# Attention and a routed feed-forward layer: the second norm in another form, scores ahead of values, one group's preparation earlier

## The chip, the cores and the metric

One core of one Trainium2 chip runs the kernel. The metric is the device time in microseconds of one execution, as the median of several runs. TensorE is called PE here, VectorE DVE, ScalarE ACT, GpSimd POOL and SyncE SP, as the profile's rows have them.

## What is computed

For each of 64 sequences of 128 tokens of width 128, in float32:

```
q      = layernorm(x) @ Wq.T + bq          # 128 x 128
k, v   = ctx @ Wk.T, ctx @ Wv.T + bv       # 77 x 128
x      = x + softmax(q k.T / sqrt(128)) v @ Wo.T + bo
n      = layernorm(x)
expert = argmax(n @ Wg)                    # one of 8 for each token
y      = x + geglu(n; w1s, w2s, w3s) + geglu(n; W1[expert], W2[expert], W3[expert])
geglu(n; a, b, c) = (gelu(n @ a) * (n @ b)) @ c      # inner width 512
```

## The kernel before

The program has two halves. The first goes over 16 groups of four sequences: attention, the second norm, the choice of the expert, the token's place in its expert's list, and the shared geglu. Each token's row (sum so far, second norm, its number) is written to lists in device memory by indirect DMAs from GpSimd. The second half goes over 41 tiles of these lists with the weights of one expert each, and scatters the results to the output. The change touches only the first half.

Every engine has its instructions in an order written out by hand, and waits on counting semaphores. The first half is a start for groups 0 and 1, and then rounds `i` = 2 to 15. Round `i` works on the scores and values of group `i`, on the attention output and second norm of group `a = i - 1`, on the down projection of the shared part of group `i - 3`, and prepares group `i + 1`. The shared up projection is cut into "chunks" of six matmuls of 512 columns: three for the gate, three for the up half (`up(n)`, lines 1098 to 1114). `QUOTA` (line 44) gives four chunks to each of rounds 2 to 11 and three to each of rounds 12 to 15.

PE's order (lines 1149 to 1203). At the start: keys, transposes, values and scores of groups 0 and 1, a small matmul into the counting bank (line 1170), then the transposes of the second norm of group 0 (`transpose_n2(0)`, line 1095), the transposes of group 1's probabilities (line 1074), the counts of group 0 (`rank` and `finish_count`, line 1129 is the helper of both), and group 2's transposes (`transpose_in`, line 1032) and keys (`keys`, line 1039). In a round: one chunk, attention output (`attend`, line 1086), a chunk, values (line 1057), a chunk, the rank counts, scores (line 1066), a chunk, half of a down projection (line 1123), transposes of norm 2, of the probabilities, the other half, the end of the counts, and transposes and keys of the next group.

What waits for what, as far as the steps need it:
- `values(i)` writes the PSUM pair `xy`, from which VectorE still reads the attention output of the group before: it waits for `residual` and `att_logits` (lines 688 to 709, semaphore `xy_read`).
- `scores(i)` waits for the evacuated keys, inputs and the probabilities of the group before.
- The gate half of `up(n)` waits for gelu `n - 1` on ScalarE (line 569), its up half for `inner(n - 1)` on VectorE (line 783). The first chunk of a group also waits for `low` (line 773), which splits the transposed second norm in two parts, after ScalarE's `evac_hi` (line 587).
- ScalarE's order in a round (lines 607 to 621): keys, inputs, two gelus, values, a gelu, a table load, exponentials (line 578), `evac_hi`, probabilities, the last gelu. The first `evac_hi(0)` stands ahead of the probabilities of group 1.
- VectorE's order in a round (lines 831 to 854): inner, residual, logits, statistics for norm 2, inner, choice of the expert, statistics for norm 1, inner, maxima of the scores (line 751), `norm2(a)` (line 744), positions (lines 764 to 769), reciprocals, low, accumulate, inner.
- GpSimd's order in a round (lines 497 to 510): four indirect DMAs of an earlier group (line 483), `rstd2(i - 1)` (lines 460, 463), the split of a weight half in two parts (lines 453 and 455, as soon as its load has landed), `rstd1` and `norm1` of group `i + 2` (lines 407 to 426). `norm2(a)` waits for `rstd2(a)`.
- SP issues the context of group `i + 2` when `values(i)` are done, and behind it the weight half that GpSimd splits next (lines 299 to 308).

`norm2` subtracts the mean and multiplies by the inverse deviation, row by row of four, both as per-partition scalars:

```
nc.vector.tensor_scalar(staged(g)[:, j, D:2 * D], res[:, g * G + j, :], st2[g % 2][:, j, 1:2],
                        rs2[g % 2][:, j:j + 1], ALU.subtract, ALU.mult)
```

Of the kernel before, what the change touches and what calls it, by code (L numbers as in the profile page):

```python
# [11 lines left out]
ALU = mybir.AluOpType  # L12
# [3 lines left out]
P = 128  # L16
B, K, D = 64, 77, 128
G = 4
# [66 lines left out]
def xattn_moe(nc, x, ctx_t, keys_in, values_in, w1s, w2s, w3s, W1, W2, W3, out):  # L85
# [5 lines left out]
    with ExitStack() as stack:  # L91
# [158 lines left out]
        def staged(g):  # L250
            return stage[g % STAGES][:, :].rearrange("p (g c) -> p g c", g=G)
# [277 lines left out]
        def _(act):  # L529
# [11 lines left out]
            def evac_keys(g):  # L541
                act.wait_ge(T.kT_ps, g + 1)
                if g >= 1:
                    act.wait_ge(T.scores_ps, g)
                nc.scalar.copy(kT[:, :].rearrange("p (g c) -> p g c", g=G)[:, :, 0:K],
                               xy[:, 0:G * K].rearrange("p (g c) -> p g c", g=G)).then_inc(T.kT_sb, 1)

            def evac_x(g):
                act.wait_ge(T.xnT_ps, g + 1)
                if g >= 1:  # L550
                    act.wait_ge(T.scores_ps, g)
                nc.scalar.copy(xnT[:, :], bank[0][:, :]).then_inc(T.xnT_sb, 1)
# [18 lines left out]
            def exponentials(g):  # L571
                act.wait_ge(T.nmax_ready, g + 1)
                act.wait_ge(T.lgx_ready, g + 1)
                if g >= 1:
                    act.wait_ge(T.prT_ps, g)
                    act.wait_ge(T.xy_read, g)
                for j in range(G):
                    last = nc.scalar.activation(pr[:, j * SC:j * SC + K], score_bank(g)[:, j * KC:j * KC + K],
                                                ACT.Exp, bias=nmx[:, j:j + 1], scale=1.0,
                                                accum_out=pr[:, j * SC + K:j * SC + SC])  # L580
                last.then_inc(T.exp_done, 1)

            def evac_hi(g):
                act.wait_ge(T.n2T_ps, g + 1)
                if g >= 2:
                    act.wait_ge(T.up_ps, NK * (g - 1))
                nc.scalar.copy(shi[g % 2], bank[7]).then_inc(T.hi_ready, 1)

            def evac_probs(g):
                act.wait_ge(T.prT_ps, g + 1)  # L590
                if g >= 1:
                    act.wait_ge(T.att_ps, g)
                nc.scalar.copy(prT[0:SC, :], score_bank(g)[0:SC, :]).then_inc(T.prT_sb, 1)
# [8 lines left out]
            evac_x(1)  # L602
            evac_values(1)
            exponentials(1)
            evac_hi(0)
            evac_probs(1)
            for i in range(2, NG):
                a = i - 1
                evac_keys(i)
                evac_x(i)  # L610
                for n in chunks(i)[0:2]:
                    gelu(n)
                evac_values(i)
                for n in chunks(i)[2:3]:
                    gelu(n)
                nc.scalar.activation(warm[:, :], ones_f[:, :], ACT.Exp)
                exponentials(i)
                evac_hi(a)
                evac_probs(i)
                for n in chunks(i)[3:]:  # L620
                    gelu(n)
# [57 lines left out]
        def _(dve):  # L679
# [59 lines left out]
            def norm2(g):  # L739
                dve.wait_ge(T.rstd2, g + 1)  # L740
                if g >= STAGES:
                    dve.wait_ge(listed[g % STAGES], G * 16 * laps(g - STAGES, STAGES))
                for j in range(G):
                    last = nc.vector.tensor_scalar(staged(g)[:, j, D:2 * D], res[:, g * G + j, :], st2[g % 2][:, j, 1:2],
                                                   rs2[g % 2][:, j:j + 1], ALU.subtract, ALU.mult)
                last.then_inc(T.n2_ready, 1)

            def maxima(g):
# [266 lines left out]
        def _(pe):  # L1015
# [11 lines left out]
            def transpose_in(g):  # L1027
                pe.wait_ge(T.xn_ready, g + 1)
                if g >= 1:
                    pe.wait_ge(T.xnT_sb, g)  # L1030
                for j in range(G):
                    last = tr(bank[0][:, j * P:(j + 1) * P], b4(xn[g % 2][:, :])[:, j, :], ident)
                last.then_inc(T.xnT_ps, 1)

            def keys(g):
                pe.wait_ge(cx_loaded[g % 2], 16 * laps(g, 2))
                if g >= 1:
                    pe.wait_ge(T.v_sb, g)
                mm(xy[:, 0:G * K], fold_k[:, :], cxT[g % 2][:, :], start=True, stop=True).then_inc(T.kT_ps, 1)

            def values(g):
                if g == 1:
                    for j in range(G):
                        at = j % 2 * VC
                        last = mm(bank[2 + j // 2][0:K, at:at + VC], cxT[g % 2][:, j * K:(j + 1) * K], fold_v[:, :],
                                  start=True, stop=True)
                    last.then_inc(T.v_ps, 1)
                    return
                pe.wait_ge(T.kT_sb, g + 1)
                if g >= 1:  # L1050
                    pe.wait_ge(T.xy_read, g)
                    pe.wait_ge(T.res_ready, g)
                if g >= 2:
                    pe.wait_ge(T.lo_ready, g - 1)
                for j in range(G):
                    at = j // 2 * 512 + j % 2 * VC
                    last = mm(xy[0:K, at:at + VC], cxT[g % 2][:, j * K:(j + 1) * K], fold_v[:, :], start=True, stop=True)
                last.then_inc(T.v_ps, 1)
# [11 lines left out]
            def transpose_probs(g):  # L1070
                pe.wait_ge(T.exp_done, g + 1)
                pe.wait_ge(T.lgx_ready, g + 1)
                for j in range(G):
                    last = tr(score_bank(g)[0:SC, j * P:(j + 1) * P], pr[:, j * SC:(j + 1) * SC], ident)
                last.then_inc(T.prT_ps, 1)
# [14 lines left out]
            def transpose_n2(g):  # L1090
                pe.wait_ge(T.n2_ready, g + 1)
                if g + 1 < NG:
                    pe.wait_ge(T.v_sb, g + 2)
                for j in range(G):
                    last = tr(bank[7][:, j * P:(j + 1) * P], staged(g)[:, j, D:2 * D], ident)
                last.then_inc(T.n2T_ps, 1)

            def up(n):
                s, k = divmod(n, NK)
                if n == 0:  # L1100
                    pe.wait_ge(T.v_sb, 2)
                    pe.wait_ge(T.wsplit_lo, 2)
                    pe.wait_ge(T.w3s_loaded, 16)
                if k == 0:
                    pe.wait_ge(T.lo_ready, s + 1)
                for w, done in ((0, T.gate_ps), (1, T.up_ps)):
                    if n >= 1:
                        pe.wait_ge((T.gelu_done, T.inner_ready)[w], n)
                    base = E * 4 * F + w * 2 * F + k * P
                    hi, lo = w12[:, base:base + P], w12[:, base + F:base + F + P]  # L1110
                    dst = bank[2 + w][:, :]
                    mm(dst, hi, shi[s % 2], start=True, stop=False)  # L1112
                    mm(dst, hi, slo[s % 2], start=False, stop=False)  # L1113
                    mm(dst, lo, shi[s % 2], start=False, stop=True).then_inc(done, 1)  # L1114
# [26 lines left out]
            def finish_count(g):  # L1141
# [27 lines left out]
            pe.wait_ge(T.consts, 3)  # L1169
            mm(bank[5][:, 0:G * E], ones_b[:, :], start_b[:, :, :].rearrange("p g e -> p (g e)"), start=True, stop=True,  # L1170
               skip_group_check=True)
            transpose_n2(0)
            transpose_probs(1)
            rank(0)
            finish_count(0)
            transpose_in(2)
            keys(2)

            for i in range(2, NG):
                a, d = i - 1, i - 3  # L1180
                down_now = 0 <= d < NG - LATE
                for n in chunks(i)[0:1]:
                    up(n)
                attend(a)
                for n in chunks(i)[1:2]:
                    up(n)
                values(i)
                for n in chunks(i)[2:3]:
                    up(n)
                rank(a)  # L1190
                scores(i)
                for n in chunks(i)[3:]:
                    up(n)
                if down_now:
                    down(d, 0)
                transpose_n2(a)
                transpose_probs(i)
                if down_now:
                    down(d, 1)
                finish_count(a)  # L1200
                if i + 1 < NG:
                    transpose_in(i + 1)
                    keys(i + 1)
# [142 lines left out]
```

## Time and profile before

| what | value |
|---|---|
| runs | 467.23 us median of 3 (467.19 to 468.31) |
| profiled execution | 465.41 us, its span 463.6 us |
| busy share of the span | PE 91%, PE's weight loads 82%, VectorE 63%, ScalarE 57%, GpSimd 53% |
| start until round 2's first chunk | 0 to 29.1 us |
| rounds 2 to 15 | 29.1 to about 232 us; a round of four chunks takes 14.6 us |
| norm1 of group 2 on GpSimd | 16.90 to 18.66 us |
| context load of group 2 issued | 12.04 us |
| logits of group 0 on VectorE (line 705) | end at 19.74 us |
| norm2 of group 0, of group 1 | 3.98 us from 20.85; 2.52 us from 38.99 |
| the routed half | from about 264 us on |

The span of the profiled execution runs from the program's first instruction to its last; the execution's own time has 1.8 us around it. A row of the timeline merges instructions of one kind that follow each other, `x4` says how many, and the brackets say how long the engine was idle before and who ended it. PE's ends are modelled, so the distance from start to start is the better measure of its pace.

### The profile page before, as it was taken

How to read it: one execution, taken by the hardware profiler on the slowest of the kernel's cores; microseconds unless marked ns; L12 is line 12 of the kernel's file. 1: busy time of each engine (PE TensorE's matmuls, PEld its weight loads, DVE VectorE, ACT ScalarE, POOL GpSimd, SP SyncE). 2: the span in 40 equal slices, each digit the busy share in tenths (PEclk: the TensorE clock that was granted, in tenths of full speed). 3: DMA queues.
4: the chain of work that ended last, by engine and by line, in shares of the span. 5: the costliest groups of instructions: out<-in, count | busy, mean ns of one | idle time of the engine just before them, and what ended most of it. 6: DMA issues, size and time to landing. Idle time of an engine off the chain costs nothing. (4 is left out here: it accounts for less than half of the span.)

```text
span 463.6 us, 10177 instructions
## 1 busy us (share of the span) xinstructions
PE 422.5 (91%) x3116; PEld 378.9 (82%) x3116; DVE 291.3 (63%) x818; ACT 265.5 (57%) x475; POOL 247.5 (53%) x388
## 2 busy tenths in 40 slices
PE   5577999999999999999798799999999999999982
PEld 5465888888888888788576689999999999999862
DVE  2757875676755776556668267567667667667532
ACT  2436565665656656565632367667677677677520
POOL 6876478766777778666762014434434434433510
PEclk9969999999999999999999899999999999999997
DMA  7122221233222432182214503223233223221015
GB/s 244 51 69 83 83 90 50 83 94 106 64 67 80 106 106 60 69 234 77 81 58 138 159 13 95 62 86 87 67 83 91 60 82 91 65 77 35 24 31 158
DMA packets 35963, 40.13 MB, mean 87 GB/s; under 512 B 4038, under 2 KB 29384, under 8 KB 35920
## 3 DMA queue, kind: packets, MB, share of 16 engines
q1 hardware_dynamic: 30144, 26.49, 21.3%
q0 software_dynamic: 5344, 12.63, 7.6%
q10 hardware_dynamic: 432, 0.48, 0.4%
q8 instruction: 21, 0.34, 0.3%
q14 instruction: 22, 0.18, 0.1%
HBM read 24.60 MB, written 15.44 MB: 86 GB/s over the span
## 5 line engine op out<-in xcount | busy, mean ns | idle before, releaser
L521 POOL DMA_INDIRECT y<-row_buf,res x61 | 59.3, 973 | 96.5 <-DVE row_buf L961 86.9
L633 ACT CAST w_t<-w 128x1024 fp32r x82 | 85.3, 1044 | 14.6 <-issue 5.8
L483 POOL DMA_INDIRECT token_rows<-stage,pos x64 | 64.2, 1004 | 25.4 <-issue 23.2
L1240 PE MATMUL bank<-xh,w_t 128*128 128x256 f32 x240 | 72.1, 300 | 1.1 <-DVE sg L942 1.1
L641 ACT ACTIVATE sge<-bank 128x512 f32<-128x512 f32 x71 | 42.4, 598 | 48.9 <-PE bank L1242 46.6
L783 DVE TENSOR_TENSOR sg<-sge,bank 128x512 f32<-128x512 f32 x64 | 43.6, 682 | 41.4 <-ACT sge L569 20.3
L1242 PE MATMUL bank<-xh,w_t 128*128 128x256 f32 x240 | 67.0, 279 | 0.0
L1241 PE MATMUL bank<-xl,w_t 128*128 128x256 f32 x240 | 67.0, 279 | 0.0
L1112 PE MATMUL bank<-parts_s,w 128*128 128x512 f32 x128 | 58.7, 458 | 7.9 <-ACT sge L569 7.4
L569 ACT ACTIVATE sge<-bank 128x512 f32<-128x512 f32 x64 | 38.5, 601 | 45.2 <-PE bank L1114 43.7
L942 DVE TENSOR_TENSOR sg<-sge,bank 128x512 f32<-128x512 f32 x60 | 41.1, 686 | 33.8 <-ACT sge L641 33.7
L1123 PE MATMUL bank<-w,sg 128*128 128x128 f32 x480 | 58.7, 275 | 0.8 <-DVE sg L783 0.8
L1123 PEld LDWEIGHTS bank<-w,sg 128*128 128x128 f32 x480 | 56.8, 192 | 2.5 <-DVE sg L783 1.6
L1113 PE MATMUL bank<-parts_s,w 128*128 128x512 f32 x128 | 51.5, 402 | 0.0
L1114 PE MATMUL bank<-parts_s,w 128*128 128x512 f32 x128 | 51.5, 402 | 0.0
L1240 PEld LDWEIGHTS bank<-xh,w_t 128*128 128x128 f32 x240 | 45.3, 189 | 2.0 <-issue 1.3
L1241 PEld LDWEIGHTS bank<-xl,w_t 128*128 128x128 f32 x240 | 45.4, 189 | 0.0
L1242 PEld LDWEIGHTS bank<-xh,w_t 128*128 128x128 f32 x240 | 45.3, 189 | 0.0
L1272 PE MATMUL bank<-res,sg 128*128 128x128 f32 x328 | 43.4, 275 | 0.9 <-DVE sg L955 0.8
L1272 PEld LDWEIGHTS bank<-res,sg 128*128 128x128 f32 x328 | 40.6, 191 | 2.6 <-DVE sg L955 1.5
L1112 PEld LDWEIGHTS bank<-parts_s,w 128*128 128x128 f32 x128 | 24.9, 194 | 21.5 <-ACT sge L569 7.3
L936 DVE COPY res<-w 128x512 f32 x41 | 18.2, 443 | 22.4 <-issue 17.1
(187 smaller groups left out, 858.0 us busy)
## 6 DMA issues: line engine op xcount, KB each, us to landing
res<-token_rows SPq DMA_DIRECT2D x30, 257.0 KB, 2.9
res<-x SPq DMA_DIRECT2D x16, 256.0 KB, 4.2
raw<-L_ffn_W SPq DMA_DIRECT2D x16, 256.0 KB, 3.9
cxT<-ctx_t SPq DMA_DIRECT2D x16, 154.0 KB, 3.2
res<-token_rows SPq DMA_DIRECT2D x11, 128.5 KB
token_rows<-padding SPq DMA_DIRECT2D x10, 128.5 KB, 3.0
token_rows<-stage,pos POOLq DMA_INDIRECT x64, 2.8
y<-row_buf,res POOLq DMA_INDIRECT x61, 2.7
```

The source lines that it names most:

```text
L483: nc.gpsimd.indirect_dma_start(rows, bass.IndirectOffsetOnAxis(ap=pos[g % 4][:, j:j + 1], axis=0), stage[g % STAGES][:, j * ROW:(j + 1) * ...
L521: nc.gpsimd.indirect_dma_start(out_rows, bass.IndirectOffsetOnAxis(ap=row_in[t.slot][:, j, 2 * D:ROW].bitcast(I32), axis=0), row_out[t.slo ...
L633: nc.scalar.copy(w12_t[t.slot % 2][:, w * 2 * F:(w + 1) * 2 * F], w12[:, bass.ds(e * (4 * F) + w * 2 * F, 2 * F)].bitcast(F32)).then_inc(T ...
L783: nc.vector.tensor_tensor(into[:, k * 512:(k + 1) * 512], sge[n % 2][:, :], bank[3][:, :], ALU.mult).then_inc(T.inner_ready, 1)
L1112: mm(dst, hi, shi[s % 2], start=True, stop=False)
L1113: mm(dst, hi, slo[s % 2], start=False, stop=False)
L1114: mm(dst, lo, shi[s % 2], start=False, stop=True).then_inc(done, 1)
L1123: last = mm(bank[1][:, j * D:(j + 1) * D], sg[g % 2][:, k * 512 + j * P:k * 512 + (j + 1) * P], w3[:, (E * NK + k) * D:(E * NK + k + 1) * ...
L1240: mm(dst, hi, xh[q][:, :], start=True, stop=False)
L1241: mm(dst, hi, xl[q][:, :], start=False, stop=False)
L1242: last = mm(dst, lo, xh[q][:, :], start=False, stop=True)
L1272: last = mm(bank[5 + j][:, 0:D], gg[t.slot % 2][:, k * wide + j * P:k * wide + (j + 1) * P], w3_t[t.slot % 2][:, k * D:(k + 1) * D], start ...
```

## The change

Three edits. The four instructions of `norm2` become `scalar_tensor_tensor`, with the inverse deviation as a second tensor, one column repeated 128 times; the result is the same. In every round PE issues `scores(i)` right behind the second chunk and ahead of `values(i)`, where it stood behind the third chunk and the rank counts. At the start PE issues group 2's transposes and keys, and then the transposes of group 1's probabilities, ahead of the transposes of norm 2 of group 0; keys of group 2 get two more waits, for `residual(0)` and `att_logits(0)`, which still read `xy`. ScalarE evacuates in the same new order.

```diff
--- before.py
+++ after.py
@@ -602,12 +602,15 @@
             evac_x(1)
             evac_values(1)
             exponentials(1)
+            evac_keys(2)
+            evac_x(2)
+            evac_probs(1)
             evac_hi(0)
-            evac_probs(1)
             for i in range(2, NG):
                 a = i - 1
-                evac_keys(i)
-                evac_x(i)
+                if i > 2:
+                    evac_keys(i)
+                    evac_x(i)
                 for n in chunks(i)[0:2]:
                     gelu(n)
                 evac_values(i)
@@ -741,8 +744,10 @@
                 if g >= STAGES:
                     dve.wait_ge(listed[g % STAGES], G * 16 * laps(g - STAGES, STAGES))
                 for j in range(G):
-                    last = nc.vector.tensor_scalar(staged(g)[:, j, D:2 * D], res[:, g * G + j, :], st2[g % 2][:, j, 1:2],
-                                                   rs2[g % 2][:, j:j + 1], ALU.subtract, ALU.mult)
+                    last = nc.vector.scalar_tensor_tensor(staged(g)[:, j, D:2 * D], res[:, g * G + j, :],
+                                                          st2[g % 2][:, j, 1:2],
+                                                          rs2[g % 2][:, j:j + 1].to_broadcast([P, D]),
+                                                          ALU.subtract, ALU.mult)
                 last.then_inc(T.n2_ready, 1)
 
             def maxima(g):
@@ -1169,12 +1174,14 @@
             pe.wait_ge(T.consts, 3)
             mm(bank[5][:, 0:G * E], ones_b[:, :], start_b[:, :, :].rearrange("p g e -> p (g e)"), start=True, stop=True,
                skip_group_check=True)
+            transpose_in(2)
+            pe.wait_ge(T.res_ready, 1)
+            pe.wait_ge(T.xy_read, 1)
+            keys(2)
+            transpose_probs(1)
             transpose_n2(0)
-            transpose_probs(1)
             rank(0)
             finish_count(0)
-            transpose_in(2)
-            keys(2)
 
             for i in range(2, NG):
                 a, d = i - 1, i - 3
@@ -1184,11 +1191,11 @@
                 attend(a)
                 for n in chunks(i)[1:2]:
                     up(n)
+                scores(i)
                 values(i)
                 for n in chunks(i)[2:3]:
                     up(n)
                 rank(a)
-                scores(i)
                 for n in chunks(i)[3:]:
                     up(n)
                 if down_now:
```

## Rows read from the trace of the kernel before

**Rows 1.** Busy time by stage: stretch, length, engines' busy time (instructions), clock, DMA, GB/s

```profile
25.10:28.50 3.40, 2.84 (x20) 2.59 (x20) 2.30 (x10) 1.17 (x2) 1.90 (x2) 0.50 0.55 154
28.50:31.90 3.40, 3.40 (x10) 2.56 (x9) 0.04 (x1) 2.09 (x3) 2.91 (x8) 0.50 0.02 5
104.10:118.70 14.60, 14.36 (x103) 12.33 (x103) 9.67 (x32) 8.98 (x20) 10.41 (x19) 1.00 0.29 84
```

The engines stand in the order PE, PE's weight loads, VectorE, ScalarE, GpSimd.

**Rows 2.** PE's waits over the span: total us, times, longest

```profile
PE xy L1095 <- DVE stage L744: 9.0, 3, 5.6
...
PE xy L1057 <- DVEq L709: 4.3, 14, 0.5
```

**Rows 3.** Timeline of PE at the start: start us, length us, engine, line

```profile
24.89 1.12 PE L1095 MATMUL xy<-identwg,stage 128*128 128x128 f32 x4 [5.62 <-DVE stage L744]
...
27.50 0.21 PE L1129 MATMUL bank<-oh,rest 128*128 128x32 bf16 x1 [0.56 <-DVE at_row L764]
...
27.63 1.09 PE L1032 MATMUL bank<-identwg,row_buf 128*128 128x128 f32 x4
...
29.11 1.07 PE L1112 MATMUL bank<-parts_s,w 128*128 128x512 f32 x1
...
32.01 1.09 PE L1086 MATMUL xy<-vb,prT 78*128 78x136 f32 x8
32.85 0.49 PE L1112 MATMUL bank<-parts_s,w 128*128 128x512 f32 x1
```

**Rows 4.** Timeline of VectorE and GpSimd at norm2(0)

```profile
20.85 3.98 DVE L744 TENSOR_SCALAR stage<-res,st,rs 128x128 f32<-128x128 f32 x4 [0.31 <-POOL rs L463]
...
20.91 0.60 POOL L453 CAST w<-raw 128x512 fp32r<-128x512 f32 x1
```

**Rows 5.** Timeline of PE in a middle round

```profile
92.80 0.40 PE L1113 MATMUL bank<-parts_s,w 128*128 128x512 f32 x1
93.04 0.39 PE L1114 MATMUL bank<-parts_s,w 128*128 128x512 f32 x1
93.67 1.12 PE L1057 MATMUL xy<-fold_v,cxT 128*77 128x136 f32 x8 [0.24 <-DVEq L709]
94.54 0.49 PE L1112 MATMUL bank<-parts_s,w 128*128 128x512 f32 x1
...
96.19 1.10 PE L1066 MATMUL bank<-kT,row_buf 128*128 128x85 f32 x8
97.08 0.47 PE L1112 MATMUL bank<-parts_s,w 128*128 128x512 f32 x1
```

**Rows 6.** Timeline of VectorE and PE in round 13 and at the last norm2

```profile
199.94 1.11 DVE L744 TENSOR_SCALAR stage<-res,st,rs 128x128 f32<-128x128 f32 x4
...
201.10 0.66 PE L1095 MATMUL xy<-identwg,stage 128*128 128x128 f32 x4
...
239.72 1.25 DVE L744 TENSOR_SCALAR stage<-res,st,rs 128x128 f32<-128x128 f32 x4 [0.44 <-POOL rs L463]
```

**Rows 7.** Lines 744, 693, 700: shortest, median, longest in ns

```profile
L744 DVE TENSOR_SCALAR stage<-res,st,rs x64: 331/341/1427, 20.8 to 240.6; 128x128 f32<-128x128 f32 x64
...
L693 DVE SCALAR_TENSOR_TENSOR res<-xy,rsm,res x64: 340/341/352, 17.5 to 235.9; 128x128 f32<-128x128 f32 x64
...
L700 DVE TENSOR_TENSOR lgw<-lgx,pr x16: 171/179/229, 19.3 to 236.9; 128x32 f32<-128x32 f32 x16
```

**Rows 8.** Timeline of GpSimd and VectorE at the split of round 2

```profile
33.16 1.30 POOL L455 TENSOR_TENSOR w<-raw,w 128x512 fp32r<-128x512 f32 x1
...
34.28 0.23 DVE L700 TENSOR_TENSOR lgw<-lgx,pr 128x32 f32<-128x32 f32 x1
```

**Rows 9.** Timeline of GpSimd, VectorE and PE around norm2 of a middle round

```profile
125.60 1.05 POOL L463 TENSOR_TENSOR rs<-ve,neghalf 128x4 f32<-128x4 f32 x1
...
127.06 1.10 DVE L744 TENSOR_SCALAR stage<-res,st,rs 128x128 f32<-128x128 f32 x4
...
129.57 0.60 PE L1095 MATMUL xy<-identwg,stage 128*128 128x128 f32 x4
```

## The prediction

> **What bounds the kernel now.** I read the busy time by stages first, then PE's waits, then the timelines of three stretches. In a middle round of attention PE is busy 14.36 of 14.60 us at full clock, with VectorE at 9.67, ScalarE at 8.98 and GpSimd at 10.41 [rows 1]: those rounds are PE's. The list of PE's waits says what is left to win [rows 2]. The 14 waits of the value matmuls for VectorE's logits add up to 4.3 us. Three waits of the transposes of the second norm add up to 9.0 us, the longest 5.6 us. The routed half after 264 us is not touched, so I count nothing there except what shifts.
>
> The long wait is at the start. PE does nothing of weight from 19.3 us to 24.89, when norm2(0) is done [rows 3]. Norm2(0) began at 20.85 and took 3.98 us for its four instructions, while GpSimd's splits ran from 20.91 on [rows 4]; unhindered, four take 1.10 us [rows 9]. Behind it PE transposes, counts from 27.50, does group 2's transposes and keys (27.63) and only then the first up chunk (29.11), all at the lower of its two clocks, 1.2 GHz, up to about 31.9 us [rows 1, 3].
>
> **Group 2's transposes and keys put forward.** Their inputs are there: norm1(2) ended at 18.66, group 2's context was asked for at 12.04, and keys(2) now also waits for the logits of group 0, done at 19.74 (all three in the table above). So both run near 19.2 to 20.5, in the idle stretch. Transpose_probs(1) runs near 22, and on ScalarE the evacuation of keys, inputs and probabilities ends before the transposes of norm2(0), so `evac_hi(0)` behind them is not held up. The moved work was 29.11 - 27.63 = 1.48 us between the count and the first up chunk [rows 3]. No DMA is in the moved steps; SP's queue waits on values and statistics, which do not move here. The count keeps its place at 27.50, since it waits for VectorE. So up(0) can start at about 27.65, or 27.85 with the price of the next part.
>
> Not all 1.46 us arrives. PE's clock was 1.2 GHz in both early stretches, although PE was busy 2.84 of 3.40 us in the first and all of the second [rows 1]. The new order makes the first no fuller, so I take the rise at the same 31.9. Then up(0) takes 27.85 to 30.6, attend(1) falls into the slow stretch (0.84 us fast, 32.01 to 32.85 [rows 3], so about 1.7 slow, its end already fast), and up(1) starts near 32.1 to 32.2 instead of 32.85. Gain **0.7 us**; the bounds are 0 (PE stays at 1.2 GHz for longer) and 1.5. Norm2(1) (38.99 in the table) and everything behind it in round 2 follow at that distance, since GpSimd's split starts at 39.21 only because its load does, and that load follows the values, which move too.
>
> **Scores in front of values.** In a middle round the last two matmuls of up(1) start at 92.80 and 93.04, about 0.24 us apart. The values could start at 93.28, but start at 93.67, so 0.39 us is lost; the scores take 97.08 - 96.19 = 0.89 us, more than that [rows 5]. They need only keys, inputs and probabilities evacuated long before. So scores fill the gap, values start at 94.16 instead of 93.67 with their wait gone, up(2) at 95.03, and up(3) at 96.68 instead of 97.08. Between up(2) and up(3) only the rank counts are left. The gate half of up(3) needs gelu(2), which sits behind the value evacuation on ScalarE and ends at about 96.65; the up half, 0.78 us later, needs `inner(2)`, ending about 97.35. Both fit by about 0.1 us. I take 0.37 us a round for the nine rounds 3 to 11: **3.3 us**. Bounds 0 (all of it comes back ahead of up(3)) and 0.39 x 9 = 3.5.
>
> What is queued behind the later values: ScalarE's gelu(2), table load and exponentials, about 0.2 us later against 1.4 us of room at the transposes. On SP the next context and weight loads wait for the values, 0.49 us later; see the second rival.
>
> Rounds 12 to 15 have three up chunks. There the transposes of norm2 start at 201.10, right at the end of norm2 (199.94 + 1.11 = 201.05) [rows 6], so PE's gain only lengthens that wait. Maxima no longer follow the scores, worth 0.1 us in rounds 13 and 14; a slightly later rstd2 may take 0.1 back. I count **0.1 us**, between -0.3 and +0.5. The last norm2 waits for GpSimd's rstd2 (idle 0.44) and then takes 1.25 instead of 1.11 us beside GpSimd's memset [rows 6]. A memset reads nothing, so the new form should not lose that 0.14: **0.1 us**.
>
> **The second norm's rows.** Alone, the two forms cost the same in the trace: `scalar_tensor_tensor` of this size is 341 ns (line 693, one input in PSUM) and `tensor_scalar` is 341 in the median (line 744), with 1427 as its longest [rows 7]. The question is the 2.88 us that norm2(0) loses beside GpSimd, and the 1.4 of norm2(1) (2.52 us in the table). The new form reads two tensors in SBUF. The nearest row of such an instruction that meets a GpSimd split is line 700 at 34.28: the split ran from 33.16 to 34.46, and line 700 took 0.23 us and ended 0.05 behind it [rows 8], against 179 ns in its median [rows 7]. From lines 693 and 744 the ends are nothing and 0.1 us each, so 0 to 0.4 for the four; it is contained in the 27.85 above. The other bound is the whole loss gone, which is the first rival.
>
> The Trainium skill, SBUF — State Buffer, section Who interferes with whom, says that a VectorE instruction with two SBUF inputs contends with a GpSimd instruction that reads SBUF. By that rule nothing of the 2.88 us comes back; the trace agrees in the one row named. The same skill, VectorE: DVE Perf Modes, section on the perf-mode tier table, gives float32 `tensor_scalar` twice the element rate of a two-tensor instruction. By it every round's norm2 would be about a quarter microsecond longer (an estimate), in 1.0 us of room, and the sum would not move; the two 341 ns do not show it.
>
> **The sum.** 0.7 + 3.3 + 0.1 + 0.1 = 4.2 us. The profiled execution took 465.41 us (span 463.6 and 1.8 around it), so it would take 461.2. The median of the runs is 467.23, 1.8 above that execution, and I carry the same difference: **463.0 us**.
>
> **Rival 1: the new form does not wait for GpSimd** (chance 0.22). Norm2(0) then ends at 21.95. PE's transposes follow the probabilities at about 22.9 instead of 24.89, and up(0) starts near 25.7, 3.4 us earlier than before; after the slow clock between 1.8 and 3.4 us of that arrive. Norm2(1) saves up to 1.4 us where PE also waits for it [rows 2]. That makes a front gain of 3.2 to 4.8 in place of 0.7, so about 7.7 in all: 459.5 us. For it: the 2.88 us are plainly a port taken by GpSimd, and the old form uses one tensor. Against it: line 700, and the second tensor does lie in SBUF.
>
> **Rival 2, slower: values later, weights later** (0.07). The chain is values(i), SP's load of a weight half, GpSimd's split, rstd1, norm1, lists, then rstd2 of the next round, norm2, transposes. In a tight round rstd2 ends at 126.65 and norm2 starts at 127.06, room 0.41; norm2 ends at 128.16 and the transposes start at 129.57, room 1.4 [rows 9]. The change takes 0.49 (later values) and 0.39 (shorter round) of it, so norm2 slips by 0.47 and about 0.5 us of room is left before PE waits. The loop spans two rounds, so a load or a list that takes longer by 2 us than now adds (2 - 0.5)/2 = 0.75 a round against 0.37 won: nine rounds give +3.4, less 0.9 from the rest, 469.7 us. It decides from about 1.3 us of extra landing time. Nothing in these rows shows such a growth; DMA is used less than a third of the time in these rounds [rows 1].
>
> **Rival 3: given back** (0.09). Gelu(2) and `inner(2)` behind the later values come 0.3 to 0.4 us too late for up(3), and the wait reappears there. Only 0.9 us of the rest remains: 466.3 us. Against it are the two margins of 0.1 us, which are thin; for it, the same.
>
> **How the numbers follow.** The forecast has the remaining 0.62. Its own spread from the bounds is 461.5 to 465. 0.3% is 1.4 us, about what a measurement of this kernel can tell from no change. Faster by over that: forecast and rival 1, 0.84. Same: rival 3, 0.09. Slower: rival 2, 0.07. The range takes in rival 1 down to 458.0, with its full clock gain left out, and goes up to 466.0, leaving out rival 2, most of rival 3 and the low tail: about 0.17.
>
> **What would show it.** Right: norm2(0) still near 4 us and norm2(1) near 2.5; keys(2) before 21 us; the first up chunk near 27.8; no wait of the values for VectorE (4.3 to near 0); rounds 3 to 11 at 14.22 us instead of 14.60; PE's waits at norm2 in rounds 12 to 14 of some tenths each. Rival 1: norm2(0) at 1.1 to 1.5 us. Rival 2: VectorE idle ahead of norm2 for GpSimd in every round and PE idle ahead of the transposes. Rival 3: a new wait at the up chunk behind the rank counts. My forecast is wrong if rounds 3 to 11 stay above 14.5 us, or if the clock at the start rises elsewhere than at 31.9 us.

## The result and the profile after

The changed kernel takes **462.47 us** (median of 16 runs, 461.12 to 466.64) against 467.66 us (16 runs) before, measured side by side. The ratio is 0.9903 with a 95% interval of 0.9884 to 0.9922, which is 3.6 to 5.4 us. Forecast were 463.0 us and a gain of 4.2. The profiled execution took 462.41 us, 3.0 less than that of before; its span is 460.6. The forecast for the profiled execution was 461.2.

The page after, engines' busy time and the clock PE was granted in 40 slices:

```profile
PE 421.8 (92%) x3116; PEld 381.4 (83%) x3116; DVE 291.3 (63%) x818; ACT 263.9 (57%) x475; POOL 247.1 (54%) x388
...
PEclk9979999999999999999998799999999999999997
```

No engine has fewer instructions than before, and their busy times moved by at most 2.5 us. PE's list of waits shows what went and what came:

```profile
PE xy L1100 <- DVE stage L747: 7.1, 7, 2.4
...
PE bank L1134 <- DVE at_row L769: 2.7, 2, 1.4
...
PE bank L1134 <- DVE oh L738: 1.2, 1, 1.2
```

Line 1100 is the transposes of norm 2, line 747 norm 2, line 1134 the counts (1095, 744 and 1129 before). The value matmuls' 4.3 us for the logits [rows 2] are gone from the list. The waits for norm 2 were three and 9.0 us; now they are seven, 7.1 us, as PE arrives earlier at what VectorE has not finished. PE's timeline of a middle round, from the end of up(1) on:

```profile
89.88 0.39 PE L1119 MATMUL bank<-parts_s,w 128*128 128x512 f32 x1
90.11 1.02 PE L1071 MATMUL bank<-kT,row_buf 128*128 128x85 f32 x8
90.96 1.09 PE L1062 MATMUL xy<-fold_v,cxT 128*77 128x136 f32 x8
91.80 0.48 PE L1117 MATMUL bank<-parts_s,w 128*128 128x512 f32 x1
...
93.42 0.50 PE L1117 MATMUL bank<-parts_s,w 128*128 128x512 f32 x1
...
93.99 0.40 PE L1119 MATMUL bank<-parts_s,w 128*128 128x512 f32 x1
94.28 0.50 PE L1117 MATMUL bank<-parts_s,w 128*128 128x512 f32 x1
```

Scores (line 1071) follow up(1) at once, and the values (1062) follow them without the 0.39 us of [rows 5]. Ahead of the last row, the up half of up(3), there is 0.29 us since the matmul before, where two follow at 0.23: a remnant of 0.06 us for `inner(2)`. PE is busy all of a middle round now (14.36 of 14.60 us in [rows 1]):

```profile
24.80:28.20 3.40, 1.93 (x13) 1.72 (x14) 2.26 (x12) 1.87 (x2) 1.89 (x2) 0.50 0.55 159
28.20:31.60 3.40, 3.40 (x12) 2.86 (x11) 1.00 (x2) 0.60 (x1) 2.65 (x8) 0.51 0.00 0
100.10:114.40 14.30, 14.30 (x104) 12.49 (x103) 10.11 (x32) 8.87 (x21) 10.85 (x20) 1.00 0.31 86
```

The start on PE, to be held against [rows 3]:

```profile
19.09 0.66 PE L1037 MATMUL bank<-identwg,row_buf 128*128 128x128 f32 x4
19.93 0.76 PE L1044 MATMUL xy<-cxT,fold_k 128*128 128x308 f32 x2 [0.18 <-ACT vb L560]
21.85 0.63 PE L1079 MATMUL bank<-identwg,pr 128*78 128x128 f32 x4 [1.17 <-ACT pr L578]
24.86 1.11 PE L1100 MATMUL xy<-identwg,stage 128*128 128x128 f32 x4 [2.37 <-DVE stage L747]
...
27.47 0.21 PE L1134 MATMUL bank<-oh,rest 128*128 128x32 bf16 x1 [1.41 <-DVE at_row L769]
...
27.69 0.76 PE L1117 MATMUL bank<-parts_s,w 128*128 128x512 f32 x1
...
30.39 1.64 PE L1091 MATMUL xy<-vb,prT 78*128 78x136 f32 x8
31.77 0.49 PE L1117 MATMUL bank<-parts_s,w 128*128 128x512 f32 x1
...
39.30 0.66 PE L1100 MATMUL xy<-identwg,stage 128*128 128x128 f32 x4 [0.92 <-DVE stage L747]
```

And VectorE with GpSimd around norm2(0) and norm2(1):

```profile
20.68 4.12 DVE L747 SCALAR_TENSOR_TENSOR stage<-res,st,rs 128x128 f32<-128x128 f32 x4 [0.30 <-POOL rs L463]
...
20.74 0.60 POOL L453 CAST w<-raw 128x512 fp32r<-128x512 f32 x1
...
37.77 1.48 DVE L747 SCALAR_TENSOR_TENSOR stage<-res,st,rs 128x128 f32<-128x128 f32 x4
...
38.47 0.63 POOL L453 CAST w<-raw 128x512 fp32r<-128x512 f32 x1 [2.63 <-DMA raw<-L_ffn_W]
```

Where the time went, by the start of the same step on PE in the two traces. The rows named norm2 are its transposes:

| point | before | after | gained so far |
|---|---|---|---|
| second up chunk | 32.85 | 31.77 | 1.08 |
| norm2(1), round 2 | 41.56 | 39.30 | 2.26 |
| norm2(3), round 4 | 71.08 | 68.27 | 2.81 |
| norm2(10), round 11 | 173.43 | 168.30 | 5.13 |
| up chunk behind PE's last long wait | 257.35 | 251.57 | 5.78 |
| first tile's transposes | 263.01 | 258.93 | 4.08 |
| end of the span | 463.6 | 460.6 | 3.0 |

So 5.8 us arrived, and this execution gave 2.8 back behind 251 us, where the change does nothing. 2.3 us of them are gone by the last matmul of the shared down projection (264.91 before, 261.43 after), and PE's clock says why; the other 0.5 us are lost later and were not followed. Two windows of before, then two of after:

```profile
254.00:258.00 4.00, 0.65 (x2) 0.56 (x3) 1.36 (x2) 2.49 (x3) 0.00 (x0) 0.89 0.38 86
258.00:262.00 4.00, 3.15 (x13) 2.13 (x12) 0.71 (x2) 0.78 (x2) 0.00 (x0) 0.68 0.77 213
```

```profile
250.00:254.00 4.00, 2.43 (x6) 1.82 (x6) 0.69 (x1) 2.12 (x4) 0.00 (x0) 0.50 0.74 195
254.00:258.00 4.00, 3.15 (x14) 2.65 (x13) 0.69 (x1) 1.04 (x1) 0.00 (x0) 0.50 0.71 203
```

Both kernels wait 3.9 us there for ScalarE and fall to 1.2 GHz. The run of before is at 1.2 GHz from 257.2 to 260.6 us, the run of after from 250.0 to 260.2, over down projections that take 3.78 us for 16 matmuls instead of 2.05. The wait is the same in all fourteen profiles, to 0.2 us, and the stretch around its end takes 3.4, 6.8 or 10.2 us. 10.2 us occur without the change too (e2, e9) and 3.4 us with it (e6, e7), so nothing ties the length to the change.

### The profile page after: what moved, and what is told of

It reads as the page before. It is cut to its first block and busy times, and to the rows that moved or that the text cites. A ratio compares the mean times of both kernels' runs of the same rounds, so it can differ in the third digit from the quotient of the medians.

```text
span 460.6 us, 10178 instructions
## 1 busy us (share of the span) xinstructions
PE 421.8 (92%) x3116; PEld 381.4 (83%) x3116; DVE 291.3 (63%) x818; ACT 263.9 (57%) x475; POOL 247.1 (54%) x388
## 5 line engine op out<-in xcount | busy, mean ns | idle before, releaser
L1128 PE MATMUL bank<-w,sg 128*128 128x128 f32 x480 | 61.0, 282 | 0.9 <-DVE sg L788 0.9
L1128 PEld LDWEIGHTS bank<-w,sg 128*128 128x128 f32 x480 | 58.9, 198 | 2.5 <-DVE sg L788 1.6
```

Of the source, the lines that this page charges most:

```text
L1128: last = mm(bank[1][:, j * D:(j + 1) * D], sg[g % 2][:, k * 512 + j * P:k * 512 + (j + 1) * P], w3[:, (E * NK + k) * D:(E * NK + k + 1) * ...
```

## The experiments

Each ratio is to the kernel before, run beside it on the same chip.

**Theories.** A: the new form gains nothing, since it waits for GpSimd's splits as the old one did, and the gain is the score order and the earlier start. B: the form is part of it; the 1.48 us of norm2(1), where 2.52 stood, spoke for that.

**e1, the changed kernel with the old form:**

```diff
-                    last = nc.vector.scalar_tensor_tensor(staged(g)[:, j, D:2 * D], res[:, g * G + j, :],
-                                                          st2[g % 2][:, j, 1:2],
-                                                          rs2[g % 2][:, j:j + 1].to_broadcast([P, D]),
-                                                          ALU.subtract, ALU.mult)
+                    last = nc.vector.tensor_scalar(staged(g)[:, j, D:2 * D], res[:, g * G + j, :], st2[g % 2][:, j, 1:2],
+                                                   rs2[g % 2][:, j:j + 1], ALU.subtract, ALU.mult)
```

> The changed kernel with norm2 as tensor_scalar again. Theory A (the new form gains nothing, because it waits for GpSimd's splits as the old one did): ratio to the kernel before 0.989 to 0.992, as the changed kernel's; norm2(0) 3.9 to 4.1 us, norm2(1) 1.3 to 1.5 us, because norm2(1) begins 0.7 us ahead of the split, whatever its form. Theory B (the short norm2(1) of the changed kernel, 1.47 us against 2.52, is the new form's doing): norm2(1) back at 2.4 to 2.6 us, every later stage 1.0 us later, ratio 0.992 to 0.995.

Measured: 0.9937 (0.9904 to 0.9970); 12 runs between 460.55 and 467.93 us. Norm2(0) took 3.99 us and norm2(1) 1.40. B fell as the cause of the short norm2(1), which is there with the old form. The ratio alone would not have said so: 0.9937 lies in B's range (0.992 to 0.995) and outside A's, and the spread of the runs was not foreseen. The interval overlaps that of the changed kernel, whose own median moved to 464.63 us when it was timed again (a3). What the form is worth in time is left to e2 and e8.

**e2, the kernel before with the new form alone** (the reverse edit):

> The kernel before with the new form of norm2 alone. Theory A: ratio 0.998 to 1.002; norm2(0) 4.0 to 4.3 us, norm2(1) 2.5 to 2.7, norm2(2) 2.6 to 2.8, the others at 1.11 to 1.15 us. Theory B: norm2(1) at 1.5 us or less and the kernel faster by 1 us or more, ratio 0.998 or lower.

Measured: 1.0016 (0.9991 to 1.0040). Norm2(0) 4.12 us, norm2(1) 2.64, norm2(2) 2.60, nearly all others 1.13 and the last 1.14. By itself the form gains nothing, as A has it. Its profiled execution, 470.79 us, was by chance one in which the clock fell again in round 2, as its windows show (clock 0.50 in the second); its first up chunk of round 3 runs there at half pace.

```profile
33.40:43.60 10.20, 8.16 (x57) 6.49 (x56) 8.61 (x28) 5.40 (x15) 5.57 (x10) 1.00 0.34 94
43.60:50.40 6.80, 5.76 (x19) 4.32 (x17) 1.92 (x3) 3.57 (x6) 3.79 (x8) 0.50 0.00 0
```

**e3, the kernel before with the scores in front of the values alone:**

```diff
+                scores(i)
                 values(i)
...
                 rank(a)
-                scores(i)
```

> The kernel before with the scores in front of the values alone. Theory A: the wait of the values for VectorE's logits goes from 4.3 us to nearly 0, rounds 5 to 11 take 14.25 to 14.3 us instead of 14.62, which is 3.2 us; in round 2 the values, and with them the load and GpSimd's split, come 0.5 us later while norm2(1) stays, so norm2(1) is 0.7 us ahead of the split and takes 1.4 us instead of 2.5, which is another 1.1 us. In all 4.0 to 4.6 us, ratio 0.990 to 0.992. Rival (the shorter norm2(1) comes from the earlier start): norm2(1) stays at 2.5 us and the gain at 3.2 us, ratio 0.993.

Measured: 0.9938 (0.9913 to 0.9964), a gain of 1.7 to 4.1 us. Rounds 5 to 11 took 14.32 us, the values' wait is gone, and norm2(1) took 1.40 us: that much as expected. But the sum of 4.0 to 4.6 us was too high; 0.9938 is nearer to the rival's ratio, though the rival's sign, a norm2(1) of 2.5 us, is not there. The profiled execution, 465.56 us and one of the slower ones, shows one thing that takes time back, in round 4:

```profile
66.73 1.05 POOL L463 TENSOR_TENSOR rs<-ve,neghalf 128x4 f32<-128x4 f32 x1
67.82 2.68 DVE L744 TENSOR_SCALAR stage<-res,st,rs 128x128 f32<-128x128 f32 x4 [1.45 <-POOL rs L463]
67.92 0.61 POOL L453 CAST w<-raw 128x512 fp32r<-128x512 f32 x1
...
70.56 0.66 PE L1095 MATMUL xy<-identwg,stage 128*128 128x128 f32 x4 [1.88 <-DVE stage L744]
```

Round 4 is the first in which GpSimd writes lists ahead of rstd2. VectorE waits 1.45 us for rstd2, starts norm2(3) just as the next split starts, loses to it, and PE waits 1.88 us. How often that happens in the other ten runs is not known.

**e4, the kernel before with the start put forward alone** (the diff's lines at the start of PE's and ScalarE's order):

> The kernel before with group 2's transposes and keys, and group 1's probabilities, put forward alone. Theory A: the first up chunk at 27.7 instead of 29.1 us, the second at 31.8 instead of 32.9; norm2(1) and the split move by the same amount, so norm2(1) stays at 2.3 to 2.6 us; the gain is 1.0 to 1.2 us, ratio 0.997 to 0.998. Rival: norm2(1) gets ahead of the split and takes 1.4 us, then the gain is 2.2 us, ratio 0.995.

Measured: 0.9978 (0.9957 to 1.0000), a gain of 0 to 2.0 us. The second up chunk came at 31.48 instead of 32.85 us; 0.41 us of that was there from the first transposes of probabilities on, which leaves 0.96. Norm2(1) and the split moved together, and norm2(1) stayed at 2.49 us. The rival fell. With e3 (2.9 us at its ratio) and e2 (-0.7) the parts add up to 3.2 us against the 3.6 to 5.4 of the whole; their intervals cover the difference.

**e5, the changed kernel with GpSimd's first splits held behind norm2(0):**

```diff
             number_rows(0)
+            pool.wait_ge(T.n2_ready, 1)
             for n in range(3):
                 split(n)
```

> The changed kernel, in which GpSimd waits for norm2(0) before its first splits, so that nothing on GpSimd reads SBUF beside it. Theory A (norm2(0) takes 4.1 us because each of its instructions waits for a split instruction, and PE waits for norm2(0)): norm2(0) takes 1.15 us, the transposes of norm2(0) start at about 22.5 us instead of 24.9, the first up chunk near 25.4 instead of 27.7, and all behind it 1.3 to 2.4 us earlier, depending on when the clock rises: 1.3 to 2.4 us under the changed kernel's time. Rival (another thing than the splits stretches norm2(0), or GpSimd's queue, 1.1 us later, gives it back): norm2(0) over 2 us, or no gain.

**e6, the same in each round too:**

```diff
+                if halves(i):
+                    pool.wait_ge(T.n2_ready, i)
                 for n in halves(i)[0:1]:
                     split(n)
```

> As e5, and in each later round GpSimd waits for that round's norm2 before it splits a weight half. Theory A: no norm2 over 1.2 us anywhere; norm2(1) and norm2(2) save 0.35 us each, the wait of PE at norm2(1) shrinks by 0.35 us; 0.3 to 0.8 us under e5, and runs that lie closer together, if the spread of the runs comes from collisions in single rounds. Rival (the wait holds up GpSimd's queue): rstd2 comes later and norm2 waits for it; no gain over e5.

Measured: e5 0.9901 (0.9863 to 0.9940), e6 **0.9867** (0.9841 to 0.9894), 460.87 us in the median and all six runs between 458.26 and 462.00. The start, from e6's trace:

```profile
20.26 1.14 DVE L750 SCALAR_TENSOR_TENSOR stage<-res,st,rs 128x128 f32<-128x128 f32 x4 [0.30 <-POOL rs L463]
...
21.47 0.61 POOL L453 CAST w<-raw 128x512 fp32r<-128x512 f32 x1 [1.10 <-DVE stage L750]
...
22.16 1.28 POOL L455 TENSOR_TENSOR w<-raw,w 128x512 fp32r<-128x512 f32 x1
22.38 1.11 DVE L741 TENSOR_TENSOR oh<-is_best,win 128x32 bf16<-128x32 f32 x1
```

Norm2(0) took 1.14 us and the transposes of norm2(0) started at 21.91 instead of 24.86. The first up chunk started at 24.53 instead of 27.69; 0.42 us of each difference was there before the splits. This shows the cause of the 4.12 us. The collision only finds another victim: the 32-column instruction of line 741, two tensors in SBUF too, now takes 1.11 us instead of 0.19. In e5 most of the gain was lost again in round 2 (transposes of norm2(1) at 38.29 us against 39.30 in the changed kernel), where norm2(1) came 0.4 us ahead of the split instead of 0.7:

```profile
35.68 2.56 DVE L748 SCALAR_TENSOR_TENSOR stage<-res,st,rs 128x128 f32<-128x128 f32 x4
36.09 0.66 POOL L453 CAST w<-raw 128x512 fp32r<-128x512 f32 x1 [0.75 <-DMA raw<-L_ffn_W]
...
38.29 0.66 PE L1101 MATMUL xy<-identwg,stage 128*128 128x128 f32 x4 [2.01 <-DVE stage L748]
```

So e5's own expectation, 1.3 to 2.4 us under the changed kernel, was missed, and its rival, that the gain is given back, held for most of it, though in another place than named. E6 holds every split, every norm2 takes 1.13 or 1.14 us, and its runs lie closer together. By the medians it is 1.9 us under e5, where 0.3 to 0.8 was expected. Its rival is there too, without undoing the gain: norm2(1) starts at 35.35 us after 1.01 us of waiting for the later rstd2. E6's interval and the changed kernel's touch (0.9894 and 0.9884), so that holding the splits beats the changed kernel is left to e8 and a3, which ran side by side.

**b2 and a2, both kernels profiled again:**

> The kernel before, profiled once more. The measured gain is 5.2 us by the medians, but 3.0 us between the two profiled executions. Theory C (runs differ by stretches in which PE's clock falls after its waits of round 2 and of the end): a profiled execution near the median of 467.7 shows one more stretch at 1.2 GHz than the first one, most likely at 40 to 50 us, which costs 1.5 to 3.5 us. Rival: the clock falls at the same places and some other wait is longer.

> The changed kernel, profiled once more. Theory C: its waits in round 2 are shorter (0.92 and 1.62 us instead of 1.67 and 1.62), so its clock falls there less often; the stretch at 1.2 GHz from 250 to 260 us is there again or is shorter, and the time follows the microseconds spent at 1.2 GHz.

Measured: before 466.03 us, after 468.49. The first answers nothing of theory C: its only stretches at 1.2 GHz are those at the start, at 257 us and at the end, and its time is again near the shortest of before's runs. The second was far above the changed kernel's usual time, and its clock did not fall less often, as theory C had it, but more: at 41.9, 72.6, 229.6 and 256.9 us. The first two falls come with longer waits, for norm2(1) and norm2(3); the waits near 230 and 257 us are as long in the first profile of after. The first longer wait comes about like this. In the first profile of after, then in a2:

```profile
33.10 1.35 POOL L455 TENSOR_TENSOR w<-raw,w 128x512 fp32r<-128x512 f32 x1
33.10 0.18 DVE L703 TENSOR_TENSOR lgw<-lgx,pr 128x32 f32<-128x32 f32 x1
```

```profile
33.10 1.29 POOL L455 TENSOR_TENSOR w<-raw,w 128x512 fp32r<-128x512 f32 x1
33.17 1.26 DVE L703 TENSOR_TENSOR lgw<-lgx,pr 128x32 f32<-128x32 f32 x1
...
38.71 2.56 DVE L747 SCALAR_TENSOR_TENSOR stage<-res,st,rs 128x128 f32<-128x128 f32 x4
...
41.33 0.66 PE L1100 MATMUL xy<-identwg,stage 128*128 128x128 f32 x4 [2.00 <-DVE stage L747]
```

Line 703 is the first instruction of the logits (700 before), with two tensors in SBUF. 0.07 us decide whether it or the split goes first. If it loses it takes 1.26 us instead of 0.18, the values follow it, norm2(1) meets the next split, and PE waits 2.00 us. Before, the pair met at 34.28, at the split's end [rows 8]; the earlier start moved them on top of each other.

**e7, the changed kernel with the fourth split held until those logits are done:**

```diff
             norm1(3)
+            pool.wait_ge(T.xy_read, 2)
             split(3)
```

> The changed kernel, in which GpSimd splits the fourth weight half only when the logits of group 1 are done. Theory D (the changed kernel's slow runs come from a race within 0.1 us: the first logits instruction of group 1, which reads two tensors in SBUF, starts at 33.1 beside GpSimd's second split instruction, and when it loses it takes 1.26 us instead of 0.18, with a longer norm2(1) and lower clocks behind it): no run above 464.5 us, the median 0.3 to 1.5 us under the changed kernel's in the same comparison, that instruction at 0.18 us. Rival: the spread comes from later rounds or the clock alone, and stays at 461 to 467.

**a3, the changed kernel again, beside it:**

> The changed kernel again, timed beside the others of this call. Theory D: two groups of runs, most at 461 to 464 us and some at 465 to 469; ratio 0.988 to 0.993.

Measured: e7 0.9941 (0.9916 to 0.9966), 461.06 to 468.61 us; a3 0.9918 (0.9890 to 0.9946), 462.17 to 469.80. In e7 the instruction took 0.18 us, in a3 it lost again, 1.27 us. Yet e7 is no faster and no steadier. Theory D fell as the cause of the spread. Its rival named later rounds or the clock alone. A later round shows in e7's profile: norm2(3) collides in round 4, 2.67 us, and PE waits 1.75 us. That cannot be the whole of it, for this execution, 462.50 us, was e7's second fastest.

```profile
67.48 2.67 DVE L748 SCALAR_TENSOR_TENSOR stage<-res,st,rs 128x128 f32<-128x128 f32 x4 [1.34 <-POOL rs L463]
67.49 0.62 POOL L453 CAST w<-raw 128x512 fp32r<-128x512 f32 x1
...
70.21 0.66 PE L1101 MATMUL xy<-identwg,stage 128*128 128x128 f32 x4 [1.75 <-DVE stage L748]
```

**e8, e6 with the old form** (the edit of e1):

> The kernel e6 (GpSimd's splits held until norm2 is done) with norm2 as tensor_scalar. Theory A (the form is worth nothing beside or away from the splits, but for the last norm2): within 0.2% of e6, ratio 0.985 to 0.989; every norm2 1.10 to 1.12 us, the last 1.25 beside GpSimd's memset instead of 1.13. Rival (the form gains through other work of GpSimd): 1 us or more over e6.

Measured: 0.9848 (0.9824 to 0.9872), 460.79 us in the median, beside e6's 460.87. With the splits out of the way the form is worth nothing that can be measured. Beside a3, run in the same comparison, holding the splits gains clear of noise: the intervals of e8 and a3 (0.9890 to 0.9946) lie apart. Only the last norm2, beside GpSimd's memset, differs, e8 ahead of e6:

```profile
231.82 1.24 DVE L750 TENSOR_SCALAR stage<-res,st,rs 128x128 f32<-128x128 f32 x4 [0.77 <-POOL rs L463]
```

```profile
231.87 1.14 DVE L750 SCALAR_TENSOR_TENSOR stage<-res,st,rs 128x128 f32<-128x128 f32 x4 [0.67 <-POOL rs L463]
```

**e9, the kernel before with every split held** (the edits of e5 and e6):

> The kernel before with GpSimd's splits held until norm2 is done, and nothing reordered on PE. Theory A: norm2(0) and norm2(1) at 1.1 us; the transposes of norm2(0) at 22.0 us instead of 24.9, the first up chunk near 26.3 instead of 29.1; the gain is 2 to 4 us, ratio 0.991 to 0.996; with the 3.2 us of the score order it accounts for e6. Rival: the reordering at the start is needed for it, and the gain is under 1 us.

Measured: 0.9925 (0.9897 to 0.9953), 2.2 to 4.8 us, 462.3 to 466.5.

```profile
20.28 1.11 DVE L747 TENSOR_SCALAR stage<-res,st,rs 128x128 f32<-128x128 f32 x4 [0.30 <-POOL rs L463]
...
21.45 1.12 PE L1098 MATMUL xy<-identwg,stage 128*128 128x128 f32 x4 [2.76 <-DVE stage L747]
```

The two waits on GpSimd alone are worth about as much (3.5 us at the ratio) as the two reorderings together (2.9 us in e1). With e3's 2.9 they make 6.4, beside 6.2 for e6.

## Why the prediction was right

**The long norm2(0) kept.** The step rested on one row that ended 0.05 us behind a split [rows 8]. The Trainium skill, SBUF — State Buffer, section Who interferes with whom, has the rule beside it, that a VectorE instruction with two SBUF inputs contends with a GpSimd instruction that reads SBUF; these traces agree. Norm2(0) took 4.12 us instead of 3.98, and 1.14 once no split ran beside it (e6). Rival 1, the new form free of GpSimd, did not happen in any of the six profiles in which that form meets a split. Each blocked instruction of the new form ends 0.15 us behind the split instruction, the old one's 0.08, which makes the 0.14 us more; 0.2 was forecast.

**Scores in front of values.** Forecast 3.3 us: nine rounds at 0.37. From round 5 to round 11 the trace gives 14.29 us a round instead of 14.62, so 0.33; the missing 0.04 fits the remnant ahead of the up half, one of the two margins that were called thin. (The other, at the gate half, is 0.03 us by the prediction's own 96.68 and 96.65, not 0.1; no wait came of it.) Rival 3 was therefore there with a sixth of its force. The nine rounds 3 to 11 brought 2.87 us by the table above (5.13 - 2.26), not 3.3, since round 4 gave only 0.04.

**The start.** Forecast 0.7 us at the second up chunk, found 1.08, of which about 0.17 is an earlier start of everything (the first transposes of probabilities are 0.17 earlier too). The first chunk began at 27.69, forecast 27.65 to 27.85, and attend(1) took 1.38 us, forecast 1.5 to 1.6. The clock rose at 31.5 us. A rise elsewhere than at 31.9 was named as a sign of being wrong; it came 0.4 us earlier, and of that 0.2 is the earlier start.

**Where sizes were off.** "Norm2(1) and everything behind it in round 2 follow at that distance" failed: the split follows the values, which moved less, so norm2(1) got 0.7 us ahead of it and took 1.48 us, another 1.2 us gained in that run. A norm2(1) near 2.5 us was among the signs of being right, and that sign failed. The rule that a split follows its load, and the load the values, was in the text; that the distance to norm2 changes with it was not worked out. In a2 and a3 the logits' lost race took it back. For rounds 12 to 15 0.1 us was counted and about 0.7 came by 251 us, most of it in rounds 14 and 15, which take 14.1 us instead of 14.4. The slow stretch at 230 us, which this run of after did not have, is no part of it: before takes 27.48 us from the transposes of norm2(14) to the up chunk at 257 us with it, and 27.47 without it (b2). The last norm2 is shorter by the 0.1 us that was forecast, 1.14 us instead of 1.25, but nothing of it arrives: it waits 1.56 us for rstd2 where it waited 0.44, and its transposes follow those of norm2(14) after 14.78 us instead of 14.66. So the terms 0.7, 3.3 and 0.2 came out as 2.26, 2.87 and 0.65 in this execution, 5.8 in all, before the clock took 2.8 back; that the sum was near is in part luck.

**Rival 2, the late rstd2,** was placed in every round and at 0.07. It is real in one: in round 4, where the lists begin, VectorE waits for rstd2 (0.93 us in after, 1.45 in e3) and norm2(3) meets the split. PE's room there is gone, and round 4 takes 14.64 us in after, 16.36 in e3 and 14.27 in e1, against 14.3 in the rounds behind it: a price between nothing and 2 us, by the run. In after the room sufficed from round 5 on, as worked out.

**The medians.** The forecast took the difference between one execution and the median over unchanged: 1.8 us. After the change it was 0.1, for the profiled run of before was near the shortest of its runs, and that of after was a middle one. So the forecast median, 463.0, came within 0.5 us of 462.47 although the forecast of the execution was 1.2 us too low. That is luck.

The mean granted clock of the single runs shows most of why before's median lies near 467.7. Of the 63 runs of before beside the experiments, 35 have a mean clock of 0.972 or less and a median of 468.11 us; the other 28 have 0.974 or more and a median of 466.13. Both profiled runs are of the second kind (0.976 and 0.979). Such a difference in the mean is about one more stretch of 3.4 us at 1.2 GHz (an estimate: half of 3.4 us in 465 is 0.004). Of the changed kernel's 16 runs only 3 have 0.972 or less; the other 13 have a median of 462.41. At like clock the gain is then near 3.7 us, an estimate over two comparisons, and the rest of the 5.2 is that before is more often at the lower mean. Whether the change does that is not shown. E2's profile shows one way to a lower mean in before's order, a clock that falls at 43.6 us.

The spread of the changed kernel has two sources. Collisions in rounds 2 and 4 are seen in four profiles (a2, a3, e3, e7), and e6 and e8, which have none in norm2, stay within 458.3 to 462.0 us. But e9 has none either and spreads over 462.3 to 466.5 us, its two fastest runs at a mean clock of 0.979 and 0.982 and the others at 0.972 to 0.974. The shares of the two are open.

## What to carry to other kernels

Where VectorE and GpSimd both read SBUF, what counted here is which instructions stand beside each other (norm2(0) takes 4.12 or 1.14 us), more than their form (4.12 or 3.98): a wait on the less urgent engine was worth about as much here as the two reorderings. A gap of PE that waits for another engine is filled by moving up work whose inputs are old; count the round again at the next wait, which is where the rest goes. After a shift, look at each pair of VectorE and GpSimd instructions that has moved closer together, since 0.07 us decided here whether an instruction takes 0.18 or 1.26 us, with 2.00 us of PE's wait behind it.

## What was not expected of the hardware

A VectorE instruction that starts ahead of GpSimd's can still lose to it: norm2(0) started at 20.68 and the cast at 20.74, and VectorE's first of four took 0.81 us. No fixed lead decides it. In norm2(2) of after the third instruction started 0.04 us ahead of the cast, took 0.34 us and won; the cast took 0.77 us instead of 0.60, so GpSimd waited in its turn, and only VectorE's last instruction took 0.70:

```profile
51.39 1.48 DVE L747 SCALAR_TENSOR_TENSOR stage<-res,st,rs 128x128 f32<-128x128 f32 x4
51.95 0.77 POOL L453 CAST w<-raw 128x512 fp32r<-128x512 f32 x1 [2.43 <-DMA raw<-L_ffn_W]
```

What else than the start decides is open. A loser with 32 columns loses as much as one with 128 (1.26 us at line 703), for it ends 0.04 us behind GpSimd's instruction (34.43 and 34.39 in a2). A memset on GpSimd, which reads nothing, held up the old form (1.24 or 1.25 us for the last norm2 in all seven profiles with it) and not the new one (1.14 in all seven with that).
